# GAT's output rows go to DRAM as whole tiles, and GpSimd scatters them in the next attention pass

## The edit

In GAT, `put_out` is gone from POOL's list. SP gets a list of its own there: `keep_out` stores each tile of `gat_out`, two DMAs, into a new DRAM array `G3`, as it stands. In the attention sums SP's list gets `load_final`, which loads tile t of `G3` into a ring of four slots `fin`, and POOL's list gets `put_final`, which scatters `fin` to `out` by `meta[0]["write"]`. POOL now does `put_final` of tile t and then `put` of tile t-11; `keep` stands at lag 10 (8 before), PE's `product_x3` at 7 (6) and ACT's `keep_xp` at 8 (6). The ring of `att_x_xp` has LONG slots in place of RING.

```diff
-def normalise(act, sem, at, s_q, q, lnq, r, neg, nm, rows, out, s_stored, s_out):
-    s = at.slot(RING)
+def normalise(act, sem, at, s_q, q, lnq, r, neg, nm, rows, out, s_stored, s_out, kept=RING, landed=16):
+    s, o = at.slot(RING), at.slot(kept)
...
-    wait(act, s_stored[s], at.uses(RING, 16))
-    act.activation(out[:, s, :], rows[:, s, :], ACT.Identity, bias=nm[:, s, :], scale=r[:, s, :]).then_inc(s_out, 1)
+    wait(act, s_stored[o], at.uses(kept, landed))
+    act.activation(out[:, o, :], rows[:, s, :], ACT.Identity, bias=nm[:, s, :], scale=r[:, s, :]).then_inc(s_out, 1)
...
-            run_unrolled(pool, [(14, put_out), (8, put_x2), (11, put_xp), (0, fetch)], T + 1)
+            run_unrolled(pool, [(8, put_x2), (11, put_xp), (0, fetch)], T + 1)
...
+        @block.sync
+        def _(sp):
+            def keep_out(at):
+                s = at.slot(RING)
+                sp.wait_ge(s_out, at.count(1, 1))
+                for a, n in CUTS:
+                    sp.dma_start(env["G3"][at.col, a:a + n, :].rearrange("o p f -> (o p) f"), out[a:a + n, s, :]).then_inc(s_wo[s], 16)
+            run_stages(sp, [(0, keep_out)], T + 1)
...
-    u, x3, x3T = ph.sb("u", [P, RING, F]), ph.sb("x3_xp", [P, RING, F + FA]), ph.sb("x3T", [128, RING, KH, P])
+    u, x3, x3T = ph.sb("u", [P, RING, F]), ph.sb("x3_xp", [P, LONG, F + FA]), ph.sb("x3T", [128, RING, KH, P])
...
+            def load_final(at):
+                s = at.slot(RING)
+                wait(sp, s_wf[s], at.uses(RING, 16))
+                load_rows(sp, fin[:, s, :], env["G3"][at.col, :, :].rearrange("o p f -> (o p) f"), s_f[s])
-            run_stages(sp, [(8, keep), (0, load)], T + 1, unroll=LONG, behind=LONG)
+            run_stages(sp, [(10, keep), (0, load), (0, load_final)], T + 1, unroll=LONG, behind=LONG)
...
+            def put_final(at):
+                s = at.slot(RING)
+                pool.wait_ge(s_f[s], at.uses(RING, 32, 32))
+                dram.scatter(d["out"], env["meta"][0]["write"][:, at.col], fin[:, s, :], s_wf[s])
-            run_unrolled(pool, [(0, put)], T + 1)
+            run_unrolled(pool, [(0, put_final), (11, put)], T + 1, LONG)
...
-            run_stages(pe, [(0, carry_over), (6, product_x3), (5, turn_x3), (2, product), (1, turn)], T + 1, unroll=LONG, behind=LONG)
+            run_stages(pe, [(0, carry_over), (7, product_x3), (5, turn_x3), (2, product), (1, turn)], T + 1, unroll=LONG, behind=LONG)
...
-                wait(act, s_k[s], at.uses(RING, 32))
-                normalise(act, ca, at, s_q, q, lnq, r, neg, nm, u, x3[:, :, 0:F], s_w, s_x3)
+                wait(act, s_k[s], at.uses(LONG, 32))
+                normalise(act, ca, at, s_q, q, lnq, r, neg, nm, u, x3[:, :, 0:F], s_w, s_x3, LONG)
...
-            run_stages(act, [(6, keep_xp), (5, copy_x3), (4, norm), (0, copy)], T + 1, unroll=LONG, behind=LONG)
+            run_stages(act, [(8, keep_xp), (5, copy_x3), (4, norm), (0, copy)], T + 1, unroll=LONG, behind=LONG)
```

More of the change, by code:

```diff
@@ L908, in run_stages, with run_unrolled @@
                 step(At(0, unroll, t - lag))
-def run_unrolled(eng, steps, total):
+def run_unrolled(eng, steps, total, ring=RING):
     most = max(lag for lag, _ in steps)
@@ L916, in run_unrolled @@
             if 0 <= t - lag < total:
-                step(At(0, RING, t - lag))
+                step(At(0, ring, t - lag))
 def bn_rows(dve, ch, hold, stats, mv, rows):
@@ L1414, in put_xp @@
                 dram.scatter(env["XP"], meta["write"][:, at.col], xa[:, s, :], s_w3[s])
-            def put_out(at):
+            run_unrolled(pool, [(8, put_x2), (11, put_xp), (0, fetch)], T + 1)
+            for s in range(RING):
+                for sem in (s_w2, s_w3):
+                    pool.wait_ge(sem[s], 16 * (T // RING + (s == 0)))
+        @block.sync
+        def _(sp):
+            def keep_out(at):
                 s = at.slot(RING)
-                pool.wait_ge(s_out, at.count(1, 1))
-                dram.scatter(d["out"], meta["write"][:, at.col], out[:, s, :], s_wo[s])
-            run_unrolled(pool, [(14, put_out), (8, put_x2), (11, put_xp), (0, fetch)], T + 1)
+                sp.wait_ge(s_out, at.count(1, 1))
+                for a, n in CUTS:
+                    sp.dma_start(env["G3"][at.col, a:a + n, :].rearrange("o p f -> (o p) f"), out[a:a + n, s, :]).then_inc(s_wo[s], 16)
+            run_stages(sp, [(0, keep_out)], T + 1)
             for s in range(RING):
-                for sem in (s_w2, s_w3, s_wo):
-                    pool.wait_ge(sem[s], 16 * (T // RING + (s == 0)))
+                sp.wait_ge(s_wo[s], 32 * (T // RING + (s == 0)))
         @block.tensor
@@ L1531, in norm_out @@
             def norm_out(at):
-                normalise(act, cb, at, s_q3, q3, lnq3, r3, neg3, nm3, v, out, s_wo, s_out)
+                normalise(act, cb, at, s_q3, q3, lnq3, r3, neg3, nm3, v, out, s_wo, s_out, landed=32)
             run_stages(act, [(2 + AHEAD, weights), (3 + AHEAD, exps1), (8 + AHEAD, exps3), (3 + AHEAD, exps2),
@@ L1919, in attention_scores, with attention_sums @@
     ph.end()
-def attention_sums(nc, env, V, score, most, ends):
+def attention_sums(nc, env, d, V, score, most, ends):
     ph = Phase(nc, "att2")
@@ L1933, in attention_sums @@
     tp3, xp = ph.ps("tp3", [128, 4, 128]), ph.ps("xp", [P, 2, 512])
+    fin = ph.sb("fin", [P, RING, F])
     s_l = [ph.sem(f"kept_rows{k}") for k in range(LONG)]
-    s_w, s_k = ([ph.sem(f"{n}{k}") for k in range(RING)] for n in ("xp_stored", "x3_kept"))
+    s_f, s_wf = ([ph.sem(f"{n}{k}") for k in range(RING)] for n in ("final_loaded", "final_stored"))
+    s_w, s_k = ([ph.sem(f"{n}{k}") for k in range(LONG)] for n in ("xp_stored", "x3_kept"))
     s_t3, s_x3T, s_xp, s_xa, s_ends = (ph.sem(n) for n in ("x3_transposed", "x3T", "xp", "xa", "ends"))
@@ L1951, in keep @@
             def keep(at):
-                s = at.slot(RING)
+                s = at.slot(LONG)
                 sp.wait_ge(s_xa, at.count(1, 1))
@@ L1955, in keep @@
                     sp.dma_start(env["D3"][at.col, a:a + n, :].rearrange("o p f -> (o p) f"), x3[a:a + n, s, :]).then_inc(s_k[s], 16)
-            run_stages(sp, [(8, keep), (0, load)], T + 1, unroll=LONG, behind=LONG)
-            for s in range(RING):
-                sp.wait_ge(s_k[s], 32 * (T // RING + (s == 0)))
+            def load_final(at):
[3 more added lines that the diff above has]
+            run_stages(sp, [(10, keep), (0, load), (0, load_final)], T + 1, unroll=LONG, behind=LONG)
+            for s in range(LONG):
+                sp.wait_ge(s_k[s], 32 * -(-(T + 1 - s) // LONG))
         @block.gpsimd
@@ L1964, in put @@
             def put(at):
-                s = at.slot(RING)
+                s = at.slot(LONG)
                 pool.wait_ge(s_xa, at.count(1, 1))
                 dram.scatter(env["XP"], meta["write"][:, at.col], x3[:, s, F:F + FA], s_w[s])
-            run_unrolled(pool, [(0, put)], T + 1)
+            def put_final(at):
[3 more added lines that the diff above has]
+            run_unrolled(pool, [(0, put_final), (11, put)], T + 1, LONG)
             for s in range(RING):
-                pool.wait_ge(s_w[s], 16 * (T // RING + (s == 0)))
+                pool.wait_ge(s_wf[s], 16 * (T // RING + (s == 0)))
+            for s in range(LONG):
+                pool.wait_ge(s_w[s], 16 * -(-(T + 1 - s) // LONG))
         @block.tensor
@@ L2034, in keep_xp @@
             def keep_xp(at):
-                s, b = at.slot(RING), at.slot(2)
+                s, b = at.slot(LONG), at.slot(2)
                 act.wait_ge(s_xp, at.count(1, 1))
@@ L2096, in attention @@
         segment_max(nc, env, "attm", score, most, H2)
-        attention_sums(nc, env, V, score, most, ends)
+        attention_sums(nc, env, d, V, score, most, ends)
 def self_scores(nc, env, V, ends, edge, loop, top):
@@ L2323, in graph_net @@
             "XP": scratch("XP", [N, FA]), "X1": scratch("X1", [N, F]), "X2": scratch("X2", [N, F]),
[L2324 removed]
+            "Y2": scratch("Y2", [NCH, 128, KH * CH]), "D2": scratch("D2", [T, P, F]), "G3": scratch("G3", [T + 1, P, F]), "D3": scratch("D3", [T + 1, P, F + FA]),
             "sorted": [scratch("by_src", [E, RC]), scratch("by_dst", [E, RC])],
```

## What the kernel has to compute

```python
x = _layernorm(x + _L0_gnn_ref(x, ...))          # GIN: segment sum, two linear layers with batch norm
x = _layernorm(x + _L1_gnn_ref(x, edge_index, W, a))    # GAT: weights by source node
x = _layernorm(x + _L2_gnn_ref(x, edge_attr_8, Wq, Wk, Wv, Wo, src, dst))   # attention by target node
x = _layernorm(x + _L3_gnn_ref(x, edge_index, W, att_src, att_dst, bias))   # GAT with self loops
return x
```

## Baseline

| | |
|---|---|
| runs | 4909.74, 4905.85, 4898.86 us; median 4905.85 us |
| profiled execution | 4900.4 us, span 4898.6 us |
| busy share of the span | PE 66%, PEld 50%, DVE 71%, ACT 54%, POOL 62% |
| GAT stage | POOL's first gather at 2761.83 us, last scatter begins at 3559.31 us |
| attention sums | SP's first load at 3919.42 us, last scatter begins at 4343.10 us |

### One profiled run, no edit

One profiled execution on the slowest core, in us unless ns is written; L12 is line 12 of the kernel. 1 busy time (PEld: TensorE's weight loads), 2 busy tenths in 40 slices (PEclk: granted clock), 3 DMA queues, 4 the chain that ended last, 5 costly groups with the idle time before them and its releaser, 6 DMA issues. The chain is left out here.

```text
span 4898.6 us, 89796 instructions
## 1 busy us (share of the span) xinstructions
PE 3233.8 (66%) x16514; PEld 2459.1 (50%) x16514; DVE 3472.8 (71%) x12339; ACT 2652.3 (54%) x6336; POOL 3036.7 (62%) x2926
## 2 busy tenths in 40 slices
PE   4999734449999977777777666666679667730000
PEld 2899722227888855555555445454468644420000
DVE  7788743335655679999999877777745666631998
ACT  0688522215666668888888566666634245520444
POOL 0466578873344357777777688888877423356788
PEclk9999855559999989999999876776689889975555
DMA  1788623324544468888888433333345334432343
GB/s 40 200 236 239 184 73 79 80 74 143 163 163 159 162 208 262 263 260 263 260 263 260 131 76 77 78 78 78 77 114 128 82 106 125 125 102 70 106 110 93
DMA packets 419070, 708.87 MB, mean 145 GB/s; under 512 B 165461, under 2 KB 253737, under 8 KB 418920
## 3 DMA queue, kind: packets, MB, share of 16 engines
q1 hardware_dynamic: 245096, 545.30, 36.8%
q0 software_dynamic: 173824, 162.17, 13.6%
HBM read 338.76 MB, written 376.24 MB: 146 GB/s over the span
## 5 line engine op out<-in xcount | busy, mean ns | idle before, releaser
L1209 PE MATMUL nodes_xp<-w_self,nodes_x3T 128*125 128x256 f32 x1600 | 448.4, 403 | 231.7 <-DVE nodes_elu L1315 231.6
L1081 POOL TENSOR_TENSOR mlp_r_parts<-mlp_r,mlp_r_parts 128x500 fp32r<-128x500 f32 x200 | 253.3, 1267 | 402.9 <-ACT mlp_r_parts L1067 393.4
L1345 POOL TENSOR_SCALAR nodes_x<-nodes_u,nodes_r,nodes_nm 125x256 f32<-125x256 f32 x800 | 446.5, 570 | 79.2 <-DVE nodes_nm L1308 79.2
L1209 PEld LDWEIGHTS nodes_xp<-w_self,nodes_x3T 128*125 128x125 f32 x1600 | 268.4, 187 | 311.9 <-issue 195.8
L1353 POOL TENSOR_TENSOR nodes_v<-nodes_elu,nodes_x 125x512 f32<-125x512 f32 x200 | 253.5, 1267 | 223.2 <-DVE nodes_elu L1315 222.0
L775 PE MATMUL gram<-gin_both,gin_am 125*128 125x257 f32 x404 | 206.5, 666 | 266.3 <-DVE gin_both L758 254.1
L178 POOL DMA_INDIRECT XP<-att_x_xp,write x101 | 128.8, 1276 | 343.9 <-ACT att_x_xp L2037 343.9
L1106 DVE BATCH_NORM_STATS2 mlp_stats<-mlp_y 128x500 f32 (+1 forms) x200 | 136.3, 681 | 254.8 <-ACT mlp_y L1057 254.8
L178 POOL DMA_INDIRECT by_src<-rank_recs,rank_place x100 | 119.6, 1196 | 291.2 <-DVE rank_recs L504 290.6
L1020 PE MATMUL mlp_y<-mlp_hT,mlp_w 128*128 128x500 f32 x1200 | 296.8, 396 | 1.6 <-DVE mlp_hT L1100 0.9
L775 PEld LDWEIGHTS gram<-gin_both,gin_am 125*128 125x128 f32 x404 | 118.3, 323 | 354.4 <-issue 322.9
(11 more groups left out here) (397 smaller groups left out, 11700.2 us busy)
## 6 DMA issues: line engine op xcount, KB each, us to landing
X<-nodes_x SPq DMA_DIRECT2D x200, 448.0 KB
Y<-mlp_y SPq DMA_DIRECT2D x100, 500.0 KB
nodes_y<-Y SPq DMA_DIRECT2D x100, 500.0 KB
rank_xin<-x SPq DMA_DIRECT2D x100, 448.0 KB
XP<-rank_xc SPq DMA_DIRECT2D x100, 448.0 KB
mlp_h<-XP SPq DMA_DIRECT2D x100, 448.0 KB
nodes_x<-x SPq DMA_DIRECT2D x100, 448.0 KB
out<-nodes_out SPq DMA_DIRECT2D x100, 448.0 KB
```

The costliest lines, as they stand in the source:

```text
L1081: pool.tensor_tensor(rp[:, s, 1, m, :], r[:, s, m, :], rp[:, s, 0, m, :], ALU.subtract).then_inc(s_rp, 1)
L1209: pe.matmul(xp[:, b, j, :], x3T[:, s, k, P * j:P * j + P], w_self[:, k, 0:F], start=(k == 0), stop=False)
L1345: pool.tensor_scalar(dst[:, s, j, :], u[:, s, j, :], r[:, s, k, j:j + 1], nm[:, s, k, j:j + 1], ALU.mult, ALU.add).then_inc(done, 1)
```

## Timing with the edit

New time over old: 0.9702, so faster.

The changed kernel took 4756.5 us (median of 4 runs, 4752.02 to 4765.5) against 4904.99 us of the kernel before (median of 4): a ratio of 0.9702, 95% interval 0.9689 to 0.9714, or 148.5 us less. In a second set of five runs it was 4756.02, ratio 0.9698 (0.9684 to 0.9712). The forecast was 4766, its range 4736 to 4822. The profiled execution of the change took 4765.5 us, span 4763.8, which is 9.0 us over its median; that of the second set took 3.4 over, and that of the kernel before, 4900.4, is 4.6 under. So lengths of stages are compared and not whole spans, and where a stage's length and the medians disagree, as in the sums, the price is taken from the medians.

What follows compares the result with a forecast made beforehand. The prediction took POOL's issue time to bound GAT and a loop of ACT and PE the sums. Its terms, -131 (GAT tiles), -10 (GAT's end) and +1 (sums' end), made -140 us: 4766 us against the median, range 4736 to 4822.

Steps and rivals of the forecast that it cites:

- What bounds GAT: GAT: POOL issues five indirect DMAs a tile back to back, so its issue time of 7.90 us sets the tile time.
- One DMA of five less: GAT: POOL's tile time falls from 7.90 to 6.39 us over 87 turns, 131 us less.
- The end of GAT: After GAT's last gather: fewer scatters left on POOL, computing then sets the end; 10 us less, bounds 3 to 13.
- keep_out on SP: GAT: two store DMAs a tile on SP, 0.86 of 6.39 us, on an otherwise idle engine; cost 0.
- The later steps: Attention sums: the ACT and PE loop keeps its length; 0 to 10 us less in all, taken as 0.
- put_final and load_final: Attention sums: POOL busy 3.1 and SP 3.2 of 4.04 us a tile, so both are covered at no cost.
- rival 2: Attention sums: put behind put_final frees x3's slots late; tile 4.53 us, 50 us given back, 4816 us; chance 0.12.
- The stated signs: Trace signs: GAT 6.3 to 6.5 us a tile, sums 4.0 to 4.1; forecast wrong if over 6.6 or 4.15.
- rival 1: GAT: compute takes over at 6.80 us a tile, so only 105 us less, 4801 us; chance 0.13.
- rival 3: Attention sums: x3's slots come free later still, tile 6.2 us, the whole gain lost, 4984 us; chance 0.04.
- rival 4: GAT: transfers, not POOL's issue, set the pace, so no change, 4906 us within 0.2%; chance 0.03.

Runs made afterwards that it cites:

- e4: Kernel before, with put_out in GAT scattering only 16 of 256 columns, into an array of its own: 4901.72 us, ratio 0.9997.
- e6: The change with put at lag 10 and GAT's scatter to XP left out, so three indirect DMAs a tile: 4711.65 us, ratio 0.9613.
- e1: GAT half of the change alone, with the attention sums of the kernel before and no final rows scattered there: 4757.98 us, ratio 0.9697.
- e5: The change with POOL's put in the sums at lag 12 in place of 11: 4866.87 us, ratio 0.9937.
- e3: The change with POOL's put in the sums at lag 10 in place of 11: 4745.34 us, ratio 0.9676.

## Afterwards

### Why the prediction was right, and where it was not

*What bounds GAT: right.* POOL's issue time did. The change shows it (four groups, 0.305 us before each), e4 shows that the bytes of put_out have no part in it, and e6 that the limit moves to compute only at three DMAs.

*One DMA of five less: right.* 6.39 a tile was taken from tiles 11 to 13, 6.35 came (the sum by the groups, 6.34, was nearer still); from the first gather of xs to the last 745.5 us became 610.9, a gain of 134.6 against 131. Three tiles of the kernel before in which the work in question had not yet begun were as good as an experiment.

*The end of GAT: right in kind, too small.* 14.1 us, against 10 with bounds of 3 and 13. The mis-sized term is what stands behind the last gat_out. The prediction took 0.86 us and "a landing of at most 4.36", taken from 500 KB for want of a nearer row, and left what follows a landing as it was: before, the next gather began some 5 us after the last scatter had landed. Now all of it, store, landing, barrier and the next pass's start, is 4.1 us. Against that, the computing lost less of its waits than the "nearer the full waits" of the sum: the last gat_out ends 4.5 us earlier, where a gain of 10 asks for about 7.

*keep_out on SP at no cost: right.* e1, which has it, gives GAT's full gain, and ACT's norm_out waited for no store.

*The later steps: the step that failed, by 10 us.* "turn_x3 after it starts 0.05 us after x3 is written, so the loop keeps its length" was read from PE's weight load; the matmul behind that load started 0.20 us after. And the wait of 1.16 us that was to go was replaced by one of 0.97. The bound (0 to 10) held but for 0.3 us, the value taken (0) did not. A shorter loop was already visible in the trace of before, one row further down.

*put_final and load_final: "covered", and that was wrong by about 10 us.* In time POOL and SP had the room. But rival 2's formula took 3.8 us for put's landing, from GAT; in the sums it took 4.7 (median of the middle) and up to 5.5, and put_final started 2.6 to 5.6 us after load_final. With the medians of the change (0.2 to keep, 2.1 to load_final, 3.5 to put_final, 1.5 to put, 4.7 to its landing) 12.0 us stand against three turns and 1.0, 12.7: a slack of 0.7 us, which the spread of the landings eats now and then. The rival was given as all or nothing by a mean; it happened in 12 and 15 of the hundred turns, and most of its cost came where the clock fell behind it, four times and twice. By the medians both failures together are near nothing, which is luck and not foresight, and so the gain was forecast 8 us too small, almost wholly by GAT.

*The stated signs.* 6.3 to 6.5 us a tile, four groups, G's store on SP: seen. "Some 140 us less" from the first gather to the last scatter: 648.6 in place of 797.5, 149 less. "4.0 to 4.1 us a tile" in the sums: 4.10 as the mean of the hundred turns, but 76 tiles in the middle's 320 us are 4.2, over the 4.15 given as a sign of a wrong forecast; and "ACT's writing of x3 without a wait" was not seen. By its own signs the part on the sums was wrong, and only its size kept it from mattering.

*Rivals 1, 3 and 4.* Compute did not take over at four DMAs; rival 4 is excluded by the result, and its mechanism, bytes that set the pace, by e4; the loss of the whole gain did not come with the change, but e5 shows that it stood one turn of lag away.

### What to carry to other kernels

Where an engine issues back to back, price a DMA by what its issue takes there, with the gap before it, not by its bytes; and look in the trace for a ramp in which that DMA isn't issued yet, since it gives the new tile time beforehand. When a second transfer is put ahead of an old one in an in-order queue, follow the slot that the old one frees round its whole ring, and compare the slack with the spread of the landings, not with their median: here one tile of lag was worth 11 us one way and 110 the other.

### What the runs showed of the hardware

A wait of 0.5 to 0.9 us on an engine that PE follows cost, where PE's granted clock fell behind it to the lower level of 1.2 GHz, another 1.4 to 2.3 us in each of two or three turns; behind other waits of 0.5 to 0.9 us it did not fall. An indirect DMA of 125 rows costs POOL the same 1.25 us for rows of 64 and of 1,024 bytes. The landing of the scatter to XP, from the start of its issue (medians of those recorded), came after 3.8 us at a DMA share of 0.30 (GAT before), 3.9 at 0.39 (GAT of the change), 4.0 at 0.51 (e5's sums), 4.7 at 0.64 (the change's) and 5.1 at 0.69 (e3's).
